# The last batch of a graph kernel, bank by bank, with two output scales on another engine

## The edit

The last batch (7) gets functions of its own. TensorE does j = 0 to 4 as before, and then, after all eight exponentials, j = 5 to 7 for the tiles of bank 0, then of bank 1, then of bank 2, with a signal behind each bank. Totals, mixing, squares, power, scale and store of batch 7 are cut in the same three parts (tiles 0 to 2, 3 to 5, 6 and 7). The scales of parts 0 and 1 are on VectorE, that of part 2 on ScalarE. The row squares of batch 7 write their unused product into `DB` and not into the output tile. Both scales of batch 5 and the first of batch 6 go from ScalarE to VectorE, and the squares and row squares of batch 6 go ahead of the exponential 3 of batch 7 on ScalarE. The diff:

```diff
--- before.py
+++ after.py
@@ -1571,6 +1571,10 @@
         res_ok = Count("res_ok", 2)
         ones_ok, x3_dve, f_dve, m_dve = (sem(n) for n in ("ones_ok", "x3_dve", "f3_dve", "m_dve"))
         z_first, res_dve = sem("z_first"), sem("res_dve")
+        att_last, sum_last, sum2_last, mix_last, ovar_last, pow_last, res_last = (
+            sem(f"{n}_last") for n in ("att", "sum", "sum2", "mix", "ovar", "pow", "res"))
+        BY_BANK = ((0, 3), (3, 6), (6, 8))
+        LAST_J = 5
 
         def att(t):
             return PS[:, t // 3, (t % 3) * (D + 1):(t % 3 + 1) * (D + 1)]
@@ -1589,17 +1593,23 @@
         @block.sync
         def _(sp):
             for b in range(B - 1):
-                res_ok.reach(sp, b)
+                if b < LAST - 2:
+                    res_ok.reach(sp, b)
+                elif b == LAST - 2:
+                    sp.wait_ge(res_dve, 2)
+                else:
+                    sp.wait_ge(res_dve, 3)
+                    res_ok.reach(sp, LAST - 2, 1)
                 sp.dma_start(out[b].rearrange("(t p) d -> p t d", p=P), XO[b % 2][:, :, :]).then_inc(out_ok.sem, 16)
                 out_ok.reach(sp, b)
-            for h in range(2):
-                if h == 0:
-                    res_ok.reach(sp, LAST, 1)
+            for k, (t0, t1) in enumerate(BY_BANK):
+                if k < 2:
+                    sp.wait_ge(res_dve, 4 + k)
                 else:
-                    sp.wait_ge(res_dve, 1)
-                sp.dma_start(out[LAST, h * HALF:(h + 1) * HALF].rearrange("(t p) d -> p t d", p=P),
-                             XO[LAST % 2][:, 4 * h:4 * h + 4, :]).then_inc(out_ok.sem, 16)
-            out_ok.reach(sp, B)
+                    sp.wait_ge(res_last, 1)
+                sp.dma_start(out[LAST, t0 * P:t1 * P].rearrange("(t p) d -> p t d", p=P),
+                             XO[LAST % 2][:, t0:t1, :]).then_inc(out_ok.sem, 16)
+            out_ok.reach(sp, B + 1)
 
         @block.scalar
         def _(act):
@@ -1673,6 +1683,27 @@
                     ins = nc.scalar.activation(XO[b % 2][:, t, :], XR[b % NR][:, t, :], ACT.Square, scale=1.0 / math.sqrt(D),
                                                accum_out=OV3[:, b % 2, t:t + 1])
                 ins.then_inc(ovar.sem, 1)
+
+            def squares_last(k):
+                t0, t1 = BY_BANK[k]
+                act.wait_ge(sum_last, k + 1)
+                opow.reach(act, LAST - 2)
+                nc.scalar.activation(SUM2[:, LAST % 2, t0:t1], SUM[:, LAST % 2, t0:t1], ACT.Square, scale=math.sqrt(LN_EPS)).then_inc(sum2_last, 1)
+
+            def row_squares_last(k):
+                act.wait_ge(mix_last, k + 1)
+                v_ok.reach(act, LAST)
+                for t in range(*BY_BANK[k]):
+                    ins = nc.scalar.activation(DB[LAST % 2][:, columns(t)], XR[LAST % NR][:, t, :], ACT.Square, scale=1.0 / math.sqrt(D),
+                                               accum_out=OV3[:, LAST % 2, t:t + 1])
+                ins.then_inc(ovar_last, 1)
+
+            def out_scale_last(k):
+                act.wait_ge(pow_last, 2 * k + 2)
+                out_ok.reach(act, LAST - 2)
+                for t in range(*BY_BANK[k]):
+                    ins = nc.scalar.activation(XO[LAST % 2][:, t, :], XR[LAST % NR][:, t, :], ACT.Copy, scale=ORS3[:, LAST % 2, t:t + 1])
+                ins.then_inc(res_last, 1)
 
             def out_scale(b, h):
                 oscale.reach(act, b)
@@ -1826,20 +1857,21 @@
             out_scale(4, 0)
             out_scale(4, 1)
             exponential(7, 2)
+            squares(6)
+            row_squares(6)
             exponential(7, 3)
             exponential(7, 4)
             exponential(7, 5)
-            squares(6)
             exponential(7, 6)
             exponential(7, 7)
-            row_squares(6)
-            out_scale(5, 0)
-            out_scale(5, 1)
-            out_scale(6, 0)
-            squares(7)
             out_scale(6, 1)
-            row_squares(7)
-            out_scale(7, 0)
+            squares_last(0)
+            row_squares_last(0)
+            squares_last(1)
+            row_squares_last(1)
+            squares_last(2)
+            row_squares_last(2)
+            out_scale_last(2)
         @block.gpsimd
         def _(pool):
             def front_power(b):
@@ -1864,6 +1896,15 @@
                 nc.gpsimd.tensor_tensor(ve, OV3[:, b % 2, :], SUM2[:, b % 2, :], ALU.add).then_inc(opow.sem, 1)
                 opow.reach(pool, b)
                 nc.gpsimd.tensor_tensor(ORS3[:, b % 2, :], ve, neg_half[:, :], ALU.pow).then_inc(oscale.sem, 1)
+
+            def out_power_last(k):
+                ts = slice(*BY_BANK[k])
+                pool.wait_ge(sum2_last, k + 1)
+                pool.wait_ge(ovar_last, k + 1)
+                pool.wait_ge(res_dve, 2)
+                nc.gpsimd.tensor_tensor(OVE3[:, LAST % 2, ts], OV3[:, LAST % 2, ts], SUM2[:, LAST % 2, ts], ALU.add).then_inc(pow_last, 1)
+                pool.wait_ge(pow_last, 2 * k + 1)
+                nc.gpsimd.tensor_tensor(ORS3[:, LAST % 2, ts], OVE3[:, LAST % 2, ts], neg_half[:, ts], ALU.pow).then_inc(pow_last, 1)
 
             def rows(b):
                 s1, s2 = S12[:, b % 2, :, 0], S12[:, b % 2, :, 1]
@@ -1975,7 +2016,8 @@
             mask(7, 6)
             out_power(5)
             out_power(6)
-            out_power(7)
+            for k in range(len(BY_BANK)):
+                out_power_last(k)
         @block.vector
         def _(dve):
             batch_norm_dve(dve, BN2, 10, 2)
@@ -2045,6 +2087,28 @@
                     t0, t1 = 3 * b0, 3 * b0 + n * (b1 - b0)
                     o = PS[:, b0:b1, 0:n * (D + 1)].rearrange("p b (n d) -> p b n d", d=D + 1)
                     nc.vector.tensor_copy(SUM[:, b % 2, t0:t1].rearrange("p (b n) -> p b n", b=b1 - b0), o[:, :, :, D]).then_inc(sum_in.sem, 1)
+
+            def totals_last(k):
+                t0, t1 = BY_BANK[k]
+                dve.wait_ge(att_last, k + 1)
+                sum2_ok.reach(dve, LAST - 2)
+                o = PS[:, k, 0:(t1 - t0) * (D + 1)].rearrange("p (n d) -> p n d", d=D + 1)
+                nc.vector.tensor_copy(SUM[:, LAST % 2, t0:t1], o[:, :, D]).then_inc(sum_last, 1)
+
+            def mixed_last(k):
+                dve.wait_ge(sum_last, k + 1)
+                res_ok.reach(dve, LAST - NR)
+                for t in range(*BY_BANK[k]):
+                    ins = nc.vector.scalar_tensor_tensor(out=XR[LAST % NR][:, t, :], in0=XA[:, LAST, t, :], scalar=SUM[:, LAST % 2, t:t + 1],
+                                                         in1=att(t)[:, 0:D], op0=ALU.mult, op1=ALU.add)
+                ins.then_inc(mix_last, 1)
+
+            def out_scale_last(k):
+                dve.wait_ge(pow_last, 2 * k + 2)
+                out_ok.reach(dve, LAST - 2)
+                for t in range(*BY_BANK[k]):
+                    ins = nc.vector.tensor_scalar(XO[LAST % 2][:, t, :], XR[LAST % NR][:, t, :], ORS3[:, LAST % 2, t:t + 1], None, ALU.mult)
+                ins.then_inc(res_dve, 1)
 
             def mixed(b):
                 sum_in.reach(dve, b)
@@ -2226,9 +2290,14 @@
             mask(7, 3)
             mask(7, 5)
             mask(7, 7)
-            totals(7)
-            mixed(7)
-            out_scale(7, 1)
+            out_scale(5, 0)
+            out_scale(5, 1)
+            out_scale(6, 0)
+            for k in range(len(BY_BANK)):
+                totals_last(k)
+                mixed_last(k)
+            out_scale_last(0)
+            out_scale_last(1)
         @block.tensor
         def _(pe):
             def released(free):
@@ -2295,6 +2364,15 @@
                     mm = nc.tensor.matmul(att(t), V[j][:, t * P:(t + 1) * P], WH[b % NW][:, j, :],
                                           start=(j == 0 and t % 3 == 0), stop=(j == NT - 1), skip_group_check=True)
                 mm.then_inc(att_pe.sem, 1)
+
+            def sums_last():
+                e_ok.reach(pe, LAST)
+                for t0, t1 in BY_BANK:
+                    for j in range(LAST_J, NT):
+                        for t in range(t0, t1):
+                            mm = nc.tensor.matmul(att(t), V[j][:, t * P:(t + 1) * P], WH[LAST % NW][:, j, :],
+                                                  start=False, stop=(j == NT - 1), skip_group_check=True)
+                    mm.then_inc(att_last, 1)
 
             pe.wait_ge(ones_ok, NW)
 
@@ -2432,9 +2510,7 @@
             sums(7, 2)
             sums(7, 3)
             sums(7, 4)
-            sums(7, 5)
-            sums(7, 6)
-            sums(7, 7)
+            sums_last()
         joined.close()
         l3.close()
         late.close()
```

## What the kernel has to compute

```python
def _L3_gnn_ref(h, adj_matrix, W, a):
    Wh = jnp.einsum('bnf,fo->bno', h, W)
    a1, a2 = (a[:Fout, 0], a[Fout:, 0])
    s1 = Wh @ a1
    s2 = Wh @ a2
    e = s1[:, :, None] + s2[:, None, :]
    e = jnp.where(e >= 0, e, ALPHA * e)
    e = jnp.where(adj_matrix[None] == 0, -jnp.inf, e)
    attention = jax.nn.softmax(e, axis=-1)
    return jnp.einsum('bij,bjo->bio', attention, Wh)
...
x = _layernorm(x + _L3_gnn_ref(x, adj, L3_gnn_W, L3_gnn_a), axis=-1)
```

## Baseline

| | us |
|---|---|
| median of 3 runs | 1181.97 |
| lowest, highest | 1177.20, 1182.33 |
| the profiled execution | 1178.76 |
| its span | 1176.9 |

### Profiler output for the unedited kernel

One profiled execution on the slowest core, in us unless ns is written; L12 is line 12 of the kernel. 1 busy time (PEld: TensorE's weight loads), 2 busy tenths in 40 slices (PEclk: granted clock), 3 DMA queues, 4 the chain that ended last, 5 costly groups with the idle time before them and its releaser, 6 DMA issues. The chain is left out here.

```text
span 1176.9 us, 16310 instructions
## 1 busy us (share of the span) xinstructions
PE 1071.9 (91%) x5930; PEld 911.0 (77%) x5930; DVE 720.8 (61%) x1502; ACT 536.9 (46%) x1052; POOL 354.5 (30%) x309
## 2 busy tenths in 40 slices
PE   6897799999999999999999979989998957889885
PEld 5676678878878878888878867878786447888885
DVE  6635563573473573573473565382555679999994
ACT  3375433343343343343342434232343655687776
POOL 2100100130140140140130040030270927888995
PEclk9999899999999999999999999999999977899998
DMA  8010000010010010010011001010101600000002
GB/s 271 1 36 1 19 1 1 18 36 0 6 48 0 0 53 0 0 53 0 0 47 43 0 28 45 1 37 18 36 19 36 217 34 1 2 19 18 19 19 72
DMA packets 34700, 36.91 MB, mean 31 GB/s; under 512 B 1325, under 2 KB 29018, under 8 KB 34650
## 3 DMA queue, kind: packets, MB, share of 16 engines
q1 hardware_dynamic: 34528, 36.25, 9.6%
q10 hardware_dynamic: 90, 0.02, 0.0%
q0 software_dynamic: 32, 0.00, 0.0%
HBM read 27.88 MB, written 8.39 MB: 31 GB/s over the span
## 5 line engine op out<-in xcount | busy, mean ns | idle before, releaser
L801 ACT ACTIVATE gate<-PS,cols 128x256 f32<-128x256 f32 (+2 forms) x312 | 155.6, 565 | 201.4 <-PE PS L94 190.0
L1888 POOL TENSOR_TENSOR VT<-VT,PENT 128x1024 f32<-128x1024 f32 x61 | 129.6, 2154 | 12.4 <-DVE VT L2038 12.4
L92 PE MATMUL PS<-XSh,WIh 128*128 128x256 f32 (+2 forms) x312 | 116.5, 373 | 16.9 <-DVE XSl L850 7.6
L2295 PE MATMUL PS<-wh,VT 128*128 128x129 f32 x1024 | 125.0, 282 | 6.3 <-DVE xr L2053 5.0
L860 DVE TENSOR_TENSOR IG<-gate 128x256 f32<-128x256 f32 (+2 forms) x48 | 24.0, 499 | 171.9 <-ACT gate L801 171.9
L2295 PEld LDWEIGHTS PS<-wh,VT 128*128 128x128 f32 x1024 | 122.1, 199 | 7.3 <-issue 5.3
L92 PE MATMUL PS<-ATh,N0h 128*128 128x512 f32 x320 | 127.0, 397 | 0.0
L597 POOL TENSOR_SCALAR VE<-MV 128x8 f32<-128x8 f32 x16 | 6.9, 432 | 396.0 <-DVE MV L539 396.0
L93 PE MATMUL PS<-ATl,N0h 128*128 128x512 f32 x320 | 125.0, 391 | 0.0
L94 PE MATMUL PS<-ATh,N0l 128*128 128x512 f32 x320 | 124.8, 390 | 0.0
L92 PE MATMUL PS<-ATh,N1h 128*128 128x512 f32 x256 | 105.7, 413 | 2.1 <-DVE N1l L887 1.7
(11 more groups left out here) (266 smaller groups left out, 2392.2 us busy)
## 6 DMA issues: line engine op xcount, KB each, us to landing
NAT<-in_adj_dram SPq DMA_DIRECT2D x8, 512.0 KB, 7.7
XL<-in_x_dram SPq DMA_DIRECT2D x8, 512.0 KB, 4.1
x_dram<-Z SPq DMA_DIRECT2D x8, 512.0 KB, 3.0
XA<-x_dram SPq DMA_DIRECT2D x8, 512.0 KB, 4.2
XN<-in_x_dram SPq DMA_DIRECT2D x7, 512.0 KB, 3.6
out_dram<-xo SPq DMA_DIRECT2D x7, 512.0 KB, 3.2
XL<-x_dram SPq DMA_DIRECT2D x4, 512.0 KB, 4.0
Z<-x_dram SPq DMA_DIRECT2D x4, 512.0 KB, 3.4
```

Of the source, the lines that this page charges most:

```text
L92: nc.tensor.matmul(out_ap, lh, rh, start=start, stop=False, skip_group_check=True)
L801: nc.scalar.activation(gates[g][:, 0:n], PS[:, g, 0:n], ACT.Tanh if g == GATE_G else ACT.Sigmoid, bias=col(C_LSTM + 4 * (p - 1) + g)).then ...
L1888: nc.gpsimd.tensor_tensor(V[j], V[j], PENT[:, j, :], ALU.add).then_inc(m_ok.sem, 1)
L2295: mm = nc.tensor.matmul(att(t), V[j][:, t * P:(t + 1) * P], WH[b % NW][:, j, :], start=(j == 0 and t % 3 == 0), stop=(j == NT - 1), skip_g ...
```

## On the chip

The edit hardly moved the run time (-0.46%).

| | before | changed |
|---|---|---|
| median of the first comparison (6 and 6 runs), us | 1182.11 | 1174.91 |
| lowest, highest, us | 1177.20, 1183.69 | 1173.33, 1178.71 |
| ratio | | 0.9954, 95% interval 0.9933 to 0.9975 |
| ratio of a second comparison (median 1175.95 of 12 runs, before 1179.25) | | 0.9968, 0.9956 to 0.9980 |
| the profiled execution, us | 1178.76 | 1178.71 |

The ratios and their intervals are estimated from all the runs; the plain quotients of the medians are 0.9939 and 0.9972. The kernel became faster, by 0.3 to 0.5%. The predicted 1180.5 us, and with it the range from 1177.2, lies above the measured 1174.91.

A forecast was written before the change was run, and what follows sets the result against it. Serial work fills 12.0 us after the last matmul; by banks, three GpSimd powers become the tail. The terms sum to 1.9 us gained, taken as 1.2 for a possible clock drop; predicted 1180.5 us, range 1177.2 to 1183.3.

The forecast's parts named there:

- The cause of the gain: Behind the last matmul: going bank by bank removes most of the serial 12.0 us; 1.2 us gained overall.
- the tail gets short: Behind the last matmul: two tiles left, mixing 0.54, squares 0.6, scale 0.4 to 0.6 us; three powers form the tail.
- TensorE gets late: Batch 7's sums: exponential 3 moves from 1153.07 to 1156.0, TensorE stands still 2 us, banks end 1163.3, 1165.1, 1166.3.
- Wrong term 1: the power: GpSimd's three last powers: each 1.64 us, about 1.9 with its add, no column discount; 5.7 us from first bank's squares.
- Wrong term 2: the last store: End of the kernel: last store issued 1.5 us before 1173.36 and half as large, say 0.35 us less.
- Wrong term 3: the clock: TensorE behind its new standstill: lowered granted clock, 0.58, may repeat, for an estimated 1.6 us; gain taken as 1.2, not 1.9.
- the late last sums: TensorE's last sums of batch 7: all wait for exponential 7 near 1161.4; 48 records at 0.1 us, last bank at 1166.3.

## Afterwards

### Why the prediction was wrong

**The cause of the gain.** The prediction had this cause right and its size wrong: it forecast 1.2 us, because it charged the powers, the last store and the clock too dearly. The last batch's end was serial: 12.0 us followed the last matmul. Cut in three by PSUM bank it takes 6.0 us, while TensorE ends 2.0 us later. Net, the stretch from the first matmul of the last batch's sums to the end went from 28.2 to 24.2 us. With this cut alone, and every scale and square of the batches ahead at its old place, the stretch was 25.5 us and the kernel 0.9977 of the time before (0.9966 to 0.9988). With the other moves alone (three scales of batches 5 and 6 on VectorE, the squares of batch 6 ahead of exponential 3 of the last batch) it was 29.5 us and no faster, 1.0007 (0.9994 to 1.0019).

**Right: the tail gets short and TensorE gets late.** The prediction had the row squares of batch 6 wait for the store of batch 4, the exponential 3 start 2.9 us late, and TensorE stand still. The row squares waited 2.19 us, the exponential came 2.9 us later on the stretch's own clock, and TensorE stood still for 1.17 and 0.32 us where 2 us were forecast. Its last 48 matmul records took 5.63 us, 0.12 us each and not 0.1, so that it ended 18.2 us into the stretch, where the prediction's times give 17.6. The direction of the net sum was right too.

**Wrong term 1: the power, the largest miss.** The prediction charged three powers of 1.64 us each, with no discount for three or two columns in place of eight, and so had GpSimd as the new tail with its last power 22.4 us into the stretch. The three took 0.85, 0.95 and 0.70 us, and the last ended 21.3 us into it. From the first bank's squares to the end of the last power it was 4.3 us and not the 5.7 forecast, and GpSimd even waited 0.89 us in it for ScalarE's squares of the second bank, which were then part of the tail. With the three powers widened to eight columns, on tiles of their own, they took 1.64, 1.75 and 1.64 us, and the stretch grew from 24.2 to 26.1 us. So the duration goes with the columns: between two and eight columns (0.70 to 1.64) it is 0.16 us a column over some 0.4 us, worked out from these two points, and three columns fit it (0.86 against 0.85). The last scale ended 23.8 us into the stretch with the wide powers and 22.0 us with the narrow ones, so they are worth 1.8 us. The prediction's times give 23.1; the 0.7 us between that and 23.8 were used up by a first bank that was ready at 14.9 and not 14.6 us, and by the links behind it, among them three wide powers with their additions that took 6.0 us and not 5.7. Net, the last scale came 1.1 us earlier than forecast.

**Wrong term 2: the last store.** The prediction gave the smaller store 0.35 us. From the last scale's end to the end of the span it was 3.6 us before and 2.2 us after, 1.4 us. With the three stores put back to two halves behind all scales, it was 3.7 us, and the stretch 25.7 us. Two things can make it, and no run tells them apart: the last store is 128 KB and not 256 KB, and those of the two other parts have mostly left when it is issued. That the second has a part is supported by the kernel cut by banks without the moves: its three stores follow each other more closely, the same 128 KB took 2.2 us to land in place of 1.8, and from the last scale to the end it was 2.8 us. In the sum this term is about 1.0 us, 1.4 less the 0.35 forecast.

**Wrong term 3: the clock.** The prediction took off a further 0.7 us because a standstill of TensorE might bring back the low rate that follows the idle 2.6 us ahead of the last batch's sums. The granted clock stayed at 1.00 in the 2 us after the standstill of 1.17 us, with 17 matmul records in 1.91 busy us, against 0.58 and 13 records in a window of 2 us that begins 2.3 us behind the idle 2.6 us. The two levels are 1.2 and 2.4 GHz. The Trainium skill, page "TensorE: Matmul & The Clock Gate", Part 1, says that the gate follows how busy the engine has been recently and knows only these two states; by that rule, the trace agrees, in that the standstill of 1.17 us, between busy stretches of 7.24 and 3.84 us, left the upper one in place.

Together: 1.2 us forecast, and 1.1, 1.0 and 0.7 missed, make the 4.0 us of the trace. The three misses had one sign; the late last sums were the only one on the other side. The stated 1180.5 us is itself 1.5 us below the 1181.97 us of before, and not the 1.2 us of the sum. The rest of the distance to the measured 1174.91 us is spread between executions: 4.0 us taken from 1181.97 would be 1178.0, inside the range of 1177.2 to 1183.3. The start of this stage shows such a spread, between 945.8 and 950.3 us in the traces, in code that no kernel changed. So the range was set round too small a gain and left little room below it for that spread.

**What the moves are worth.** Alone, the moved scales and squares lengthen the stretch by 1.4 us. On top of the cut by banks they give 1.3 us (25.5 to 24.2). Without them ScalarE's scales of batches 5 and 6 hold up the first bank's squares: mixed at 1161.05 us there, squared from 1164.55 us. About 0.7 us of the 1.3 is an earlier last scale (22.7 to 22.0 us into the stretch), and 0.6 lies behind it, at the last store. That gain belongs to the scales on VectorE, which, added to the cut by banks, give 1.2 us (25.5 to 24.3). These parts are read from single traces; in the runs the intervals of the two kernels (0.9966 to 0.9988 and 0.9956 to 0.9980) overlap. The squares of batch 6 ahead of exponential 3 are worth next to nothing: with them back behind the exponentials the stretch was 24.3 us and the ratio 0.9968 (0.9958 to 0.9978). TensorE ended 1.7 us earlier then, and VectorE, held by the power of batch 6, took the first totals at 16.0 us into the stretch, against 14.9 us in the changed kernel.

### What to carry to other kernels

At the end of a kernel nothing is left to overlap with, so a serial chain behind the last matmul is worth cutting into parts, even where the cut delays that matmul by 2 us; size each link by its own width, and do not take a small instruction for a fixed cost before rows of two widths say so. Count the last transfer from the last producer to the end of the span, and make it small and not close behind others. A move of work between engines that loses by itself can gain once another change makes that engine the one waited for, and a stretch marked off by two events in the trace tells a gain of 0.3% where spans of single executions do not.

### What the runs showed of the hardware

- GpSimd's power on 128 partitions takes 0.70 us for two columns, 0.85 to 0.95 for three and 1.64 for eight, while its addition takes about 0.2 us at all three widths.
- GpSimd's small instructions took longer beside VectorE's mask additions, which add two SBUF operands: the same addition over eight columns took 1.19 us and the power 2.51 us, in place of 0.20 and 1.64. Beside VectorE's mixing, which reads one operand from PSUM, the power took 1.67 us. No run takes the mask additions away; the reading rests on the times. The Trainium skill, page "GPSIMD Engine Reference", Key points, says that GpSimd shares its SBUF interfaces with VectorE and that there is contention with VectorE instructions with two SBUF inputs; the trace agrees. The rows, from the timeline of the changed kernel, and one on the three mask additions (shortest, median and longest in ns, start of the first and of the last):

```profile
1154.83 6.39 DVE L2044 TENSOR_TENSOR VT<-VT,PENT 128x1024 f32<-128x1024 f32 x3
...
1158.95 1.19 POOL L1896 TENSOR_TENSOR OVE<-OV,SUM 128x8 f32<-128x8 f32 x1
...
1160.22 2.51 POOL L1898 TENSOR_TENSOR ORS<-OVE,neg_half 128x8 f32<-128x8 f32 x1
...
1162.70 0.20 POOL L1896 TENSOR_TENSOR OVE<-OV,SUM 128x8 f32<-128x8 f32 x1
...
1162.97 1.64 POOL L1898 TENSOR_TENSOR ORS<-OVE,neg_half 128x8 f32<-128x8 f32 x1
...
L2044 DVE TENSOR_TENSOR VT<-VT,PENT x3: 1219/2173/3151, 1154.8 to 1160.0; 128x1024 f32<-128x1024 f32 x3
```

The addition that took 1.19 us stood beside the second mask addition, the one of 3.15 us, and ended at 1160.14, just after it. The power of 2.51 us began at 1160.22 beside the last mask addition, which ended at 1161.22. VectorE seems held up as well: its three mask additions of one size took 2.17, 3.15 and 1.22 us, and the first two ran while GpSimd was adding masks of its own until 1158.99.
